# Expert blocks of 256 rows, and some that two experts share

**Profile.** The page is one execution under the profiler, slowest core; times in us unless marked ns, Lnnn a source line. Parts: engine busy times, 40 slices in busy tenths (PEclk is TensorE's granted clock), DMA queues, the critical chain, the costliest instruction groups (busy, mean ns, idle before and its releaser), DMA issues.

```text
span 415.0 us, 12422 instructions
## 1 busy us (share of the span) xinstructions
PE 376.3 (91%) x3840; PEld 333.7 (80%) x3840; DVE 301.3 (73%) x982; ACT 273.2 (66%) x609; POOL 253.5 (61%) x250
## 2 busy tenths in 40 slices
PE   3579999999999999999899988999999999999940
PEld 1267878787878788878899987899999997999940
DVE  6266877888888879785668967678777762687863
ACT  4338889988989897878666654566666666354400
POOL 6860120176767666675988977417777774777771
PEclk9999999999999999999999999999999999999985
DMA  4559573648373648734355458656666652233222
GB/s 146 165 158 236 187 213 107 169 137 229 121 206 113 198 126 275 257 106 157 115 179 162 147 168 262 210 169 201 188 185 204 199 146 64 77 83 103 77 76 70
DMA packets 57159, 66.30 MB, mean 160 GB/s; under 512 B 9092, under 2 KB 47748, under 8 KB 57096
## 3 DMA queue, kind: packets, MB, share of 16 engines
q1 hardware_dynamic: 47640, 49.66, 40.4%
q0 software_dynamic: 6352, 13.02, 10.8%
q10 hardware_dynamic: 3104, 2.83, 2.1%
HBM read 35.82 MB, written 29.29 MB: 157 GB/s over the span
## 4 chain that ended last, share of the span: by engine, by line
PE 60%; POOL 13%; DVE 9%; issue 7%; ACT 4%; DMA 4%; ACTq 1%; SPq 1%; DVEq 0%; POOLq 0%
PE psum L1500 14%; PE psum L1359 8%; POOL k_heads L626 8%; PE psum L1376 6%; PE psum L1480 4%; PE psum L1481 4%; PE psum L1482 4%; PE psum L1339 3%; PE psum L1470 3%; DVE max_cols L918 3%; POOL q_stack L626 2%; PE psum L1306 2%; PE psum L1349 2%; POOL expd L631 1%; PE psum L1316 1%
## 5 line engine op out<-in xcount | busy, mean ns | idle before, releaser
L564 POOL DMA_INDIRECT rows_by_expert<-xn_all,row_of x96 | 96.4, 1004 | 44.6 <-ACT probs L712 22.4
L804 ACT ACTIVATE probs<-psum,b1c 128x256 f32<-128x256 f32 x152 | 63.9, 471 | 32.4 <-PE psum L1482 29.0
L1500 PE MATMUL psum<-w_all,probs 128*128 x608 | 80.1, 275 | 0.0
L1500 PEld LDWEIGHTS psum<-w_all,probs 128*128 128x128 f32 x608 | 74.1, 191 | 0.2
L626 POOL DMA_INDIRECT k_heads<-outs_by_block,back_row x60 | 58.2, 971 | 24.3 <-issue 16.2
L712 ACT ACTIVATE probs<-psum 77x512 f32<-77x512 f32 x128 | 68.9, 590 | 2.8 <-PE psum L1359 1.5
L918 DVE TENSOR_REDUCE max_cols<-psum 128x4 fp32r<-128x312 f32 x128 | 55.2, 472 | 7.3 <-PE psum L1339 6.9
L1359 PE MATMUL psum<-q_stack,k_heads 128*77 128x128 f32 x512 | 54.1, 243 | 0.5 <-ACT q_stack L704 0.2
L1359 PEld LDWEIGHTS psum<-q_stack,k_heads 128*77 128x77 f32 x512 | 43.7, 151 | 12.7 <-issue 5.5
L1480 PE MATMUL psum<-q_parts,w_ring 128*128 128x256 f32 x152 | 49.0, 322 | 3.4 <-ACT probs L804 1.4
L1060 DVE CAST w_ring<-w 128x512 fp32r x76 | 34.9, 459 | 22.7 <-issue 19.9
(11 more groups left out here) (155 smaller groups left out, 769.7 us busy)
## 6 DMA issues: line engine op xcount, KB each, us to landing
w_raw<-rows_by_expert SPq DMA_DIRECT2D x76, 128.0 KB
outs_by_block<-probs SPq DMA_DIRECT2D x62, 128.0 KB
q_stack<-q_split SPq DMA_DIRECT2D x21, 256.0 KB
q_split<-q_parts SPq DMA_DIRECT2D x7, 512.0 KB, 3.5
k_heads<-k_split SPq DMA_DIRECT2D x90, 39.0 KB
rows_by_expert<-zeros SPq DMA_DIRECT2D x27, 128.0 KB, 4.2
k_split<-w_all SPq DMA_DIRECT2D x8, 312.0 KB, 2.2
x_all<-in_x SPq DMA_DIRECT2D x8, 256.0 KB, 4.8
```

Source lines behind the costliest of these rows:

```text
L564: nc.gpsimd.indirect_dma_start(xd[:, :], bass.IndirectOffsetOnAxis(ap=row_of[:, r, m:m + 1], axis=0), xn2_all[:, r * GB + m // K, :], None ...
L804: nc.scalar.activation(hid[u % 2][:, c, :], psum[:, 2 + c, 0:BLK], ACT.Gelu, bias=b1c[:, bass.ds(e * CR + (CS + c), 1)]).then_inc(gelu_don ...
L1500: ins = nc.tensor.matmul(psum[:, 4 + u % 2 * 2, b * P:(b + 1) * P], hid[u % 2][:, c, b * P:(b + 1) * P], w2_all[:, bass.ds(expert_of[u] * ...
```

**Starting point.**

| what | value |
|---|---|
| time, median of 3 runs | 419.06 us (417.01 to 419.25) |
| profiled execution, span | 415.0 us (its own device time is not listed; the runs' median stands beside it) |
| TensorE matmul busy | 376.3 us, 91% |
| VectorE busy | 301.3 us, 73% |
| ScalarE busy | 273.2 us, 66% |
| GpSimd busy | 253.5 us, 61% |
| mean granted TensorE clock | 0.984 of full speed |
| chain of waits, shares of the span | TensorE 60%, GpSimd 13%, VectorE 9% |

**Task.**

```python
x = x + tanh(g_xattn) * attention(layernorm(x), ctx, ctx)

h = layernorm(x)
shared = gelu(h @ sW1 + sb1) @ sW2 + sb2                 # 128 -> 512 -> 128
weights = softmax(h @ gW + gb)                            # 15 experts
topv, topi = top_k(weights, 3)
gated = (one_hot(topi, 15) * topv[..., None]).sum(-2)
each = gelu(einsum('btd,edf->ebtf', h, rW1) + rb1) @ rW2 + rb2   # 128 -> 256 -> 128
x = x + tanh(g_ffn) * (shared + einsum('ebtd,bte->btd', each, gated) + h)
```

**Modification.** Each half now has 32 blocks in place of 38. The rows of an expert are counted in units of 128. Blocks 0, 1 and 2 of every four take 256 rows of one expert; every fourth block ("paired") takes two units of 128 rows, each with an expert of its own. A paired block loads its rows with two transfers and the two experts' layer 1 weights, unrounded, from HBM with two more. It is not split into a rounded part and a rest; layer 1 multiplies in plain float. Its gelu and its bias are applied for each unit. Outputs are stored at places that the table gives, by unit: every group of four blocks has two more words to read for this, and a paired block's codes and experts are read too. All block stores are on SyncE's queue (14 of the first half's were on ScalarE's). The tables are built by more and other small operations, one step per block in place of one per two. GpSimd's power for the softmax of the last two groups goes; ScalarE's Exp does it beside the shared expert. The routing of the last groups, the scatters and the second half's pads (128 rows each) are moved to earlier blocks; the scatters go out four in three blocks instead of one in one.

```diff
+    NF = BT * K // BLK
+    NT = E + 1
+    NB = NF + NT // 2
-    NB = BT * K // BLK + E - 1
+    PAIRED = NX - 1
+    def paired(u):
+        return u % NX == PAIRED
...
             def load_rows(u):
...
-                if v % 3 == 0:
-                    word = sp.value_load(block_words[0:1, half * NW + v // 3:half * NW + v // 3 + 1], min_val=0, max_val=(1 << 24) - 1)
+                at = half * 4 * NW + v // NX
+                if v % NX == 0:
+                    word = sp.value_load(block_words[0:1, at:at + 1], min_val=0, max_val=(1 << 24) - 1)
...
+                if not paired(u):
+                    sp.dma_start(x_rows[u % NX], xd[half][bass.ds(codes[u] * BLK, BLK), :].rearrange("(p c) d -> p c d", c=BC)).then_inc(rows_in[u % NX], 16)
+                    return
+                word = sp.value_load(block_words[0:1, at + NW:at + NW + 1], min_val=0, max_val=(1 << 18) - 1)
+                codes[u] = (word % 512, word // 512)
+                for i in range(2):
+                    sp.dma_start(x_rows[PAIRED][:, i, :], xd[half][bass.ds(codes[u][i] * P, P), :]).then_inc(rows_in[PAIRED], 16)
+                if u >= NX:
+                    sp.wait_ge(l1_done, (u - NX + 1) * CR)
+                for i in range(2):
+                    of = half * SLOTS + NF + v // NX * 2 + i
+                    e = sp.value_load(block_expert[0:1, of:of + 1], min_val=0, max_val=E - 1)
+                    sp.dma_start(pair_w1[:, i], w1_chunks[:, bass.ds(e * CR + CS, CR), :]).then_inc(pair_w1_in, 16)
...
             def store_rows(u):
                 half, v = divmod(u, NB)
+                at = half * 4 * NW + 2 * NW + v // NX
+                if v % NX == 0:
+                    word = sp.value_load(block_words[0:1, at:at + 1], min_val=0, max_val=(1 << 21) - 1)
...
+                if not paired(u):
+                    sp.dma_start(yd[half][bass.ds(outs[u] * P, BLK), :].rearrange("(p c) d -> p c d", c=BC), y_rows[u % NY]).then_inc(rows_out[u % NY], 16)
+                    return
+                word = sp.value_load(block_words[0:1, at + NW:at + NW + 1], min_val=0, max_val=(1 << 14) - 1)
+                outs[u] = (word % OUT_CODES, word // OUT_CODES)
+                for i in range(2):
+                    sp.dma_start(yd[half][bass.ds(outs[u][i] * P, P), :], y_rows[PAIRED][:, i, :]).then_inc(rows_out[PAIRED], 16)
...
-                if not 20 <= u - NY < 34:
-                    store_rows(u - NY)
-                if 24 <= u < 34:
+                store_rows(u - NY)
+                if 20 <= u < 30:
                     sp.wait_ge(pads_ready, 2)
-                    pad_rows(1, u - 24)
+                    pad_rows(1, u - 20)
...
             def layer1(u):
...
+                    if paired(u):
+                        for i in range(2):
+                            ins = nc.tensor.matmul(ps[:, i * P:(i + 1) * P], pair_w1[:, i, c, :], xs_whole[:, i * P:(i + 1) * P], start=True, stop=True)
+                        ins.then_inc(l1_done, 1)
+                        continue
```

More of the change, by code:

```diff
@@ L43, in flamingo_kernel, with rounds, wholes @@
     BC = BLK // P
-    NB = BT * K // BLK + E - 1
+    NX = NY = 4
+    NF = BT * K // BLK
+    NT = E + 1
+    NB = NF + NT // 2
     NU = 2 * NB
-    NW = -(-NB // 3)
-    NX = NY = 4
+    NW = NT // 2
+    SLOTS = NF + NT
+    PAIRED = NX - 1
+    assert NF == (NX - 1) * NW and NB % NX == 0
     AREA = 4096
     SPARE = (E - 1) * AREA + BT + 2 * BLK
+    LEAST = BT * K // P
+    UNITS = LEAST + NT
+    OUT_CODES = 128
+    assert UNITS + E // 2 * BC + NT <= OUT_CODES
     HALF_ROWS = (E + 1) * AREA
     VP = 64
-    ROUTE = 11
+    ROUTE = 8
+    TABLE = 6
     PIECES = -(-NCH // 4)
     TABLE_AT = HALF * GB + 9
-    xd = nc.dram_tensor("rows_by_expert", [2 * HALF_ROWS, D], F32)
+    xd = [nc.dram_tensor(f"rows_by_expert{h}", [HALF_ROWS, D], F32) for h in range(2)]
     qd = nc.dram_tensor("q_split", [2, P, 2, GT], F32)
     kd = nc.dram_tensor("k_split", [2, P, 2, GK], F32)
-    yd = [nc.dram_tensor(f"outs_by_block{h}", [NB * BLK, D], F32) for h in range(2)]
+    yd = [nc.dram_tensor(f"outs_by_unit{h}", [(OUT_CODES + 1) * P, D], F32) for h in range(2)]
+    def paired(u):
+        return u % NX == PAIRED
+    def rounds(r, n):
+        return n * (2 * 16 if r == PAIRED else 16)
+    def wholes(u):
+        return u + 1 - (u + 1) // NX
     with ExitStack() as ctx:
@@ L88, in flamingo_kernel @@
         expert_iota = con[:, at:at + E]
[L89 to L95, removed]
+        expert_base = con[:, at + E:at + 2 * E]
+        before = con[:, at + 2 * E:at + 3 * E]
+        at += 3 * E
+        floors = con[:, at:at + 2]
+        pair_vals, unit_vals, expert_vals, one_col = (con[:, at + 2 + i:at + 3 + i] for i in range(4))
+        at += 6
+        slot_iota = con[:, at:at + SLOTS]
+        unit_iota = con[:, at + SLOTS:at + SLOTS + NT]
+        spare_codes = con[0:1, at + SLOTS + NT:at + 2 * SLOTS + NT]
+        spare_outs = con[0:1, at + 2 * SLOTS + NT:at + 3 * SLOTS + NT]
         after_r = sb("after_r", [P, P], F32R)
@@ L130, in flamingo_kernel @@
         shifted, expd = (sb(n, [P, GB, E + K]) for n in ("shifted", "expd"))
-        total, inverse = (sb(n, [P, GB]) for n in ("total", "inverse"))
+        late_shifted = sb("late_shifted", [P, 2 * GB, E + K])
+        total, inverse = (sb(n, [P, 2 * GB]) for n in ("total", "inverse"))
         picked = sb("picked", [P, GB, K, E])
@@ L138, in flamingo_kernel @@
         counts = sb("counts", [EP, 2])
[L139 to L145, removed]
+        filled = sb("filled", [P, 4])
+        slot_of = sb("slot_of", [P, 4])
+        block_at = sb("block_at", [P, SLOTS + NT])
+        block_code, block_out = (sb(f"block_{n}", [1, SLOTS]) for n in ("code", "out"))
+        block_pairs = sb("block_pairs", [1, 2, NW])
+        block_words = sb("block_words", [1, 2 * 4 * NW], I32)
+        block_expert = sb("block_expert", [1, 2 * SLOTS], I32)
         pad_count = sb("pad_count", [1, EP])
@@ L156, in flamingo_kernel @@
         picks_r = w1_ring[KS:KT].rearrange("p r m c f -> p (r m c f)")[:, 0:HQ * GK]
-        w1_now = [w1_ring[:, r] for r in range(NX)]
+        w1_now = [w1_ring[:, r] for r in range(PAIRED)]
         q_flat = q_parts[:].rearrange("p m t -> p (m t)")
@@ L276, in flamingo_kernel @@
         expanded = sem("expanded")
+        back_step = sem("back_step")
+        filled_step = sem("filled_step")
         filled_out = sem("filled_out")
@@ L492, in _ @@
                     send_k(g + 2)
+                if t == 8 or t == 12:
+                    clear_outs(t // 4 - 2)
                 if 25 <= t < 28:
@@ L503, in _ @@
             sp.dma_start(b2_all, b2.partition_broadcast(P)).then_inc(b2_in, 16)
+            outs = {}
             def store_rows(u):
                 half, v = divmod(u, NB)
-                sp.wait_ge(y_ready, u + 1)
-                sp.dma_start(yd[half][v * BLK:(v + 1) * BLK, :].rearrange("(p c) d -> p c d", c=BC), y_rows[u % NY]).then_inc(rows_out[u % NY], 16)
+                at = half * 4 * NW + 2 * NW + v // NX
+                if v % NX == 0:
+                    word = sp.value_load(block_words[0:1, at:at + 1], min_val=0, max_val=(1 << 21) - 1)
+                    outs[u] = word % OUT_CODES
+                    outs[u + 1] = word // OUT_CODES % OUT_CODES
+                    outs[u + 2] = word // (OUT_CODES * OUT_CODES)
+                sp.wait_ge(y_ready, u + 1)
+                if not paired(u):
[5 more added lines that the diff above has]
+                    sp.dma_start(yd[half][bass.ds(outs[u][i] * P, P), :], y_rows[PAIRED][:, i, :]).then_inc(rows_out[PAIRED], 16)
             for u in range(NX, NU):
@@ L563, in scatter @@
                 for m in range(first, end):
-                    nc.gpsimd.indirect_dma_start(xd[:, :], bass.IndirectOffsetOnAxis(ap=row_of[:, r, m:m + 1], axis=0),
+                    nc.gpsimd.indirect_dma_start(xd[half][:, :], bass.IndirectOffsetOnAxis(ap=row_of[:, r, m:m + 1], axis=0),
                                                  xn2_all[:, r * GB + m // K, :], None).then_inc(scattered[half], 16)
@@ L620, in gather @@
                     for q in range(NY):
-                        pool.wait_ge(rows_out[q], 16 * len(range(q, NB * (half + 1), NY)))
+                        pool.wait_ge(rows_out[q], rounds(q, NW * (half + 1)))
                 if j < NG - 1:
@@ L625, in gather @@
                     b, k = divmod(m, K)
-                nc.gpsimd.indirect_dma_start(back[j][:, k * GB + b, :], None, yd[half][:, :],
+                nc.gpsimd.indirect_dma_start(back[j][:, k * GB + b, :], None, yd[half][0:UNITS * P, :],
                                              bass.IndirectOffsetOnAxis(ap=back_row[:, j, b * K + k:b * K + k + 1], axis=0)).then_inc(back_in[j] if j < NG - 1 else last_in[b], 16)
[L629 to L633, removed]
-            later = [(NG - 3, m) for m in range(1, GB * K)] + [(r, m) for r in (NG - 2, NG - 1) for m in range(GB * K)]
[L636 to L640, removed]
```

(198 more changed lines are left out.)

100 lines of the change are left out of this document (53 added, 47 removed).

**Forecast.** SyncE's queue was taken to bound the expert stage: 154 us, less 4 for loads issued ahead, plus 5 for pads, some 155 against 151. About 4 us more, with the gathers as before, gave 423 us, range 401 to 434.

**After the run.** The kernel now needs 8.2% more time.

The changed kernel took 452.52 us (median of 4 runs, 451.98 to 453.24) against 419.07 us: a ratio of 1.082, with a 95% interval of 1.079 to 1.0849. It is slower by 33 us, and lies above the predicted range.

What follows compares the result with a forecast made beforehand.

Steps and rivals of the forecast that it cites:

- SyncE's queue would take over from TensorE as the limit: Expert stage: four blocks take about 9.6 us on SyncE against 7.5 on TensorE; about 4 us more.
- the price of SyncE's work for four blocks: Expert stage: twelve transfers and six words, 10.2 us, about 9.6 if the second of a pair is a little cheaper.
- the pads: Expert stage, SyncE's queue: pads add 5 us to the stage.
- the predicted stage of 155 us: Expert stage: 16 x 9.6 is 154 us, less 4 for loads issued ahead, plus 5 for pads; before, 151.
- TensorE's work: Expert stage: TensorE's demand falls from 138 us to 119, with about 2.0 us a paired block.
- TensorE stayed the limit: Expert stage, rival: SyncE's transfers and reads overlap enough, 19 us come off, 400 us; faster by over 0.5%: 0.36.
- the gathers behind the stage: After the expert stage: GpSimd's 48 gathers follow its last store, so the end moves by nearly as much.

**Why the prediction had the direction right and the size wrong.**

**Main cause, foreseen.** The prediction said that SyncE's queue would take over from TensorE as the limit of the expert stage, at a cost of about 4 us, and gave slower a chance of 0.52. The limit was foreseen, the cost was not: the kernel is 33 us slower because the expert stage became bound by SyncE's issuing. The paired blocks raise SyncE's work for every four blocks from eight transfers and about 1.3 table words to twelve transfers and six words. Within the stage SyncE waited 46.4 of 138 us before and 3.9 of 169 after. With fixed places instead of all of SyncE's table reads, and every transfer, byte and matmul kept, the changed kernel took 405.6 us instead of 452.5, and TensorE was busy for 57.4 of 60 us again. With 8 KB in place of 128 KB in each transfer of a paired block's weights, 3.9 MB less at the same number of transfers, it took 451.5 us.

The notes called the Trainium skill say on the page "DMA: Bandwidth & Descriptors", section "Issuing engines are not separate DMA queues", that issuing from several engines saves only the time that a sequencer takes to initiate a transfer, usually small beside the transfer. The runs agree on what is saved, but here that was the limit: about 0.6 us for each issue, and 1.16 with a table word.

**The step that failed: the price of SyncE's work for four blocks.** The prediction priced twelve transfers at 0.57 us and six words at 0.56, which is 10.2 us, and then cut it to 9.6 on a guess that the second transfer of a pair would be cheaper. It is not: it comes 0.59 us after the first. In one set of four blocks of the changed kernel (342.91 to 353.50 us), six issues without a word took 0.60 us each on average and six with a word 1.16, together 10.6. The 0.57 came from one pair of rows; another pair of the same timeline of the kernel before, a store at 299.70 us and the load behind it at 300.33, was already 0.63 apart. Over seven sets in the second half (paired stores from 287.95 to 364.70 us) the mean was 10.96, since some issues last longer; why they do is open. The difference of 1.36 us from 9.6, over 16 sets, is 22 us.

**A second mis-sized term: the pads.** The second half's pads (ten transfers on SyncE that write zero rows behind an expert's rows) were put at 5 us. The three sets of blocks that hold them (paired stores from 243.92 to 287.95 us) took 44.0 us, 11.1 more than three ordinary ones, of which 1.5 were a wait for the pads to land. Every second pad reads a table word: five came about 1.15 us after the issue ahead, the other five 0.56 to 0.60 us, 8.7 us together. The 11.1 us are 6 more than predicted. With these two corrections the predicted stage of 155 us becomes 183; it measured 184.8 (and the stage before, which the prediction put at 151, measured 153.1).

**Not foreseen: 3.6 us ahead of the stage.** The stage's first layer 1 matmul began at 196.2 us against 192.6. In the profiled run of the changed kernel, two transfers that ScalarE issued at 9.81 us took 2.54 us (1.14 in the kernel before), and TensorE stood still for 2.40 us behind the next ScalarE step (before 0.78). TensorE was then busy for 5.05 of the 10 us from 10 to 20 us (before 5.59), and from 20 to 30 us its granted clock was 0.50, the lower of its two levels (1.2 GHz), where it was 1.00 before. Four variants of the changed kernel run nearly the same code ahead of the stage; there the two transfers took 1.02 to 1.19 us, and the stage began at 193.4 to 194.1 us. So less than half of the 3.6 us seems to go with the change; which part of it is not settled.

**What was right.** TensorE's work did fall: with SyncE relieved of the reads, the changed kernel beat the kernel before by 13 us (405.6 against 418.3), where the prediction reckoned 19 if TensorE stayed the limit; four blocks took 8.0 us, not the 7.5 that were summed up from the matmuls. And the gathers behind the stage carried its end over: 69.2 us from the last store to the end, before 69.3.

**What to carry to other kernels.**

Count what the issuing queue does for each step as one counts an engine: transfers, words read, and registers computed, at prices taken from back-to-back rows. No line of busy time shows it; the sign here was that its waits vanished (46.4 us of 138 before, 3.9 of 169 after). Before splitting a step into smaller transfers with addresses from a table, see how long that queue now waits in each step: that is all it can take. Moving the issues to a computing engine brings its full worth only if nothing there stands behind them: the paired blocks' weight transfers on ScalarE's queue took the changed kernel from 452.5 to 433.1 us, issued only once to 419.8.

**What was not expected of the hardware.**

- A table word costs SyncE about as much as a transfer. In the expert stage, with fixed addresses in place of words, the starts of its transfers were 0.48 us apart; without a word but with an address from a register, about 0.60; with a word, 1.16.
- ScalarE pays about as much: two issues with their reads, moved to its queue, held its next gelu for 2.47 us; on SyncE the same two take about 2.25 us (1.14 and 1.11).
- TensorE's granted clock fell in some stretches in which it idled: it was 0.77 of full speed from 240 to 255 us, where TensorE was busy for 11.7 of 15 us, against 1.00 before in the same stretch (13.7 of 15). Of its two levels, 2.4 and 1.2 GHz, the lower was thus granted for part of it. Idling alone does not tell when: from 330 to 345 us TensorE was busy for 10.6 of 15 us, and the clock was 1.00. The lower clock followed from SyncE's pace: without the reads it was 1.00 from 240 to 300 us.
